# Fills spread over slots 24 to 54 with z in the bank of its x, and product pairs added on POOL in 18 of 64 slots

**Profiler page.** One profiled execution on the slowest core, in us unless ns is written; L12 is line 12 of the kernel. 1 busy time (PEld: TensorE's weight loads), 2 busy tenths in 40 slices (PEclk: granted clock), 3 DMA queues, 4 the chain that ended last, 5 costly groups with the idle time before them and its releaser, 6 DMA issues. The chain is left out here.

```text
span 4776.7 us, 37547 instructions
## 1 busy us (share of the span) xinstructions
PE 3991.7 (84%) x9232; PEld 1700.7 (36%) x9232; DVE 4298.0 (90%) x3568; ACT 2855.6 (60%) x5589; POOL 3521.1 (74%) x3194
## 2 busy tenths in 40 slices
PE   4678797978989798897978989797897978879676
PEld 1233343433334243343434334343343433334232
DVE  3499999899999999989999998989999999999995
ACT  1466666656665666666656666666666666666552
POOL 2286968778686786968778686886868778696784
PEclk8889898989999899998989999898998989999898
DMA  2302012120121212012121211212012120211200
GB/s 57 111 24 98 25 42 91 38 100 27 59 72 42 95 31 100 27 40 91 40 98 31 79 48 47 91 36 98 29 36 96 40 93 31 92 39 40 78 18 13
DMA packets 123337, 279.79 MB, mean 59 GB/s; under 512 B 20576, under 2 KB 20576, under 8 KB 123120
## 3 DMA queue, kind: packets, MB, share of 16 engines
q1 hardware_dynamic: 123120, 277.41, 17.6%
HBM read 242.72 MB, written 34.64 MB: 58 GB/s over the span
## 5 line engine op out<-in xcount | busy, mean ns | idle before, releaser
L491 POOL TENSOR_TENSOR bx<-u,b_all 128x1024 f32<-128x1024 f32 x1024 | 2412.4, 2360 | 709.6 <-DVE hs L1059 684.1
L1059 DVE TENSOR_TENSOR_SCAN hs<-hs,bx 128x1024 f32<-128x1024 f32 x1024 | 2343.1, 2288 | 229.8 <-ACT hs L619 149.8
L784 PE MATMUL ys<-prod,ident 128*128 128x512 f32 x4096 | 2011.7, 632 | 535.7 <-DVE zs L1019 452.7
L784 PEld LDWEIGHTS ys<-prod,ident 128*128 128x128 f32 x4096 | 798.1, 201 | 1608.4 <-issue 951.7
L619 ACT ACTIVATE hs<-dt,neg_a 128x512 f32<-128x512 f32 x2048 | 1331.6, 682 | 33.1 <-ACT states L615 0.2
L1036 DVE TENSOR_TENSOR prod<-hs,c_all 128x1024 f32<-128x1024 f32 x1024 | 1246.5, 1217 | 15.2
L615 ACT ACTIVATE states<-hs 128x2 f32<-128x2 f32 x1022 | 173.8, 170 | 1116.7 <-DVE prod L1036 1113.1
L748 PE MATMUL post_bank<-w_out,zs 128*128 128x512 f32 x1024 | 461.9, 594 | 13.7 <-DVE post_x L921 11.3
L748 PE MATMUL xb<-xnT,w_in 128*128 128x512 f32 x1024 | 464.2, 596 | 5.4 <-ACT zs L682 4.1
L748 PE MATMUL pre_bank<-xnT,w_in 128*128 128x512 f32 x1024 | 460.9, 593 | 2.1 <-ACT zs L682 2.1
L748 PE MATMUL post_bank<-ffn_wT,post_qT 128*128 128x512 f32 x512 | 273.7, 685 | 106.5 <-ACT post_qT L575 106.5
(11 more groups left out here) (120 smaller groups left out, 3524.8 us busy)
## 6 DMA issues: line engine op xcount, KB each, us to landing
w_in<-in_L_attn_W_in SPq DMA_DIRECT2D x256, 256.0 KB, 2.6
b_all<-params_d SPq DMA_DIRECT2D x128, 512.0 KB, 5.3
c_all<-params_d SPq DMA_DIRECT2D x128, 512.0 KB, 5.2
pre_x<-in_L_attn_x SPq DMA_DIRECT2D x64, 256.0 KB, 2.8
skip_d<-pre_l SPq DMA_DIRECT2D x64, 256.0 KB, 2.0
post_x<-skip_d SPq DMA_DIRECT2D x64, 256.0 KB, 2.7
out_dram<-post_x SPq DMA_DIRECT2D x64, 256.0 KB, 2.2
dt_raw<-params_d SPq DMA_DIRECT2D x16, 256.0 KB, 3.4
```

What stands on the lines that cost most here:

```text
L491: pool.tensor_tensor(bx[:, (m + 1) % 2, :, :], u[:, k % 2, :].rearrange("p (o t) -> p o t", o=1).to_broadcast((P, 2, BT)), b_all[:, 2 * q: ...
L784: ins = pe.matmul(ys[:, :], ident[:, :], prod[:, pair % PRODS, h, :], start=i + h == 0, stop=i + h == PAIRS)
L1059: dve.tensor_tensor_scan(hs[:, m % RING, :, :].rearrange("p h t -> p (h t)"), hs[:, m % RING, :, :].rearrange("p h t -> p (h t)"), bx[:, m ...
```

**Timings so far.**

| | before |
|---|---|
| median of 3 runs | 4778.97 us (4774.72 to 4779.82) |
| profiled execution, its own time | 4778.5 us |
| span of the profile | 4776.7 us |
| PE busy | 3991.7 us (84%) |
| DVE busy | 4298.0 us (90%) |
| ACT busy | 2855.6 us (60%) |
| POOL busy | 3521.1 us (74%) |
| mean granted TensorE clock | 0.924 |

**Task.**

```python
x = x + 0.5 * _L0_ffn_ref(_layernorm(x, axis=-1), L0_ffn_weight, L0_ffn_bias)
x = x + _L0_attn_ref(_layernorm(x, axis=-1), ...)
x = x + 0.5 * _L0_ffn_ref(_layernorm(x, axis=-1), L0_ffn_weight, L0_ffn_bias)
# _L0_ffn_ref: both operands rounded to an fp6 grid in blocks of 32, then xd @ wd.T + bias
# _L0_attn_ref:
xn = _rmsnorm(x, norm_w)
x_proj, z = jnp.split(xn @ W_in, 2, axis=-1)            # 1024 channels each
xc = _silu(_causal_depthwise_conv(x_proj, conv_w, conv_b))   # 4 taps
ssm_params = xc @ W_x                                   # dt_raw, Bp (16), Cp (16)
dt = jax.nn.softplus(dt_raw * w_dt + b_dt)
A_bar = jnp.exp(dt[..., None] * A)                      # 16 states per channel
Bx = dt[..., None] * Bp[:, :, None, :] * xc[..., None]
h = a * h + bx                                          # the scan over time
y = jnp.sum(h * c[:, None, :], axis=-1)
y = (y + xc * D_param) * _silu(z)
return y @ W_out + residual
```

**Modification.**

- The fills move from slots 28 to 50 to slots 24 to 54. To make room the feed-forward and norm ahead of them start four slots earlier (AHEAD from -11 to -15), and the tables of the SiLU steps follow. Chunk c's x and z now share a bank (`pre_bank` for odd chunks, else `xb`).
- In 18 of the 64 slots (`ADDED`, between slots 24 and 50) POOL adds the two units of a product in SBUF, and PE then multiplies only one unit by the identity.
- The first column of B goes through a small tensor in DRAM (`first_b_d`) to all partitions, in place of POOL's copy; at a block's start POOL carries the states in pair by pair (`carry_into_pair`) and so waits for one load of B at a time.
- On ACT, the decay of the first column stands one slot earlier and the reset of that column is a step of its own (`reset_column`), one slot later than the decay was. On PE, the sums of the fourth slot of each chunk stand behind the fills and post steps.

```diff
@@ -41,18 +41,18 @@
-AHEAD = -11
+AHEAD = -15
 X_LOAD, X_STATS, X_RSTD, X_QUANT, X_TRANS, X_EVAC, X_FFN, X_RES, X_RSTD2, X_NORM2, X_STORE, X_TRANS2, X_EVAC2 = (
...
-IN_SLOT = [28, 31, 34, 37, 40, 43, 46, 49, 29, 32, 35, 38, 41, 44, 47, 50]
+IN_SLOT = [24, 28, 31, 35, 38, 42, 45, 49, 29, 33, 36, 40, 43, 47, 50, 54]
 IN_TURN = [sorted(IN_SLOT).index(m) for m in IN_SLOT]
-SILU_SLOT = [38, 38, 38, 47, 47, 47, 53, 53]
-Z_SILU_SLOT = [8, 8, 15, 15, 15, 21, 21, 21]
+SILU_SLOT = [37, 37, 37, 47, 47, 47, 53, 53]
+Z_SILU_SLOT = [6, 6, 6, 11, 11, 11, 18, 18]
 PROJ_SLOT = [45, 46, 46, 48, 49, 50, 54, 54]
-W_SLOT = (0, 27)
+W_SLOT = (0, 23)
 PARAM_SLOT, DT_SLOT = 56, 59
@@ -62,6 +62,7 @@
 SUMS = [(-2,), (-1,), (), (0, 1), (2,), (3,), (4,), (5,)]
+ADDED = [m for m in range(24, 52) if m % PAIRS in (0, 1, 2, 5, 7)]
 GATE = 2
@@ -151,6 +152,7 @@
         params_d = nc.dram_tensor("params_d", [NP, BT], f32, kind="Internal").ap()
+        first_b_d = nc.dram_tensor("first_b_d", [NS, 1], f32, kind="Internal").ap()
         skip_d = nc.dram_tensor("skip_d", [SKIPS, TILES, P, DM], f32, kind="Internal").ap()
@@ -276,9 +280,9 @@
-        def in_bank(kind, c):
-            return xb if (kind == "x") == (c % 2 == 0) else pre.bank
+        def in_bank(c):
+            return pre.bank if c % 2 else xb
@@ -353,10 +357,17 @@
                         wait(sp, b_loaded[q], nb * 16)
+                    wait(sp, first_b_loaded, nb * 16)
+                    with nc.allow_non_contiguous_dma(reason="one column of sixteen rows"):
+                        sp.dma_start(first_b_d, params[1:1 + NS, 0:1]).then_inc(first_b_stored, 16)
                     sp.dma_start(params_d, params).then_inc(params_stored, 16)
...
                     sp.dma_start(dt_raw[:, :], params_d[0:1, :].to_broadcast((P, BT))).then_inc(dt_raw_loaded, 16)
+                    wait(sp, first_b_stored, (nb + 1) * 16)
+                    wait(sp, first_b_scaled, nb * CH)
+                    sp.dma_start(first_b[:, :], first_b_d.rearrange("n o -> o n").to_broadcast((P, NS)))\
+                        .then_inc(first_b_loaded, 16)
                 for q in range(PAIRS):
@@ -460,33 +471,40 @@
                 u0 = u[:, k % 2, 0:1]
-                if k == 0:
-                    for q in range(PAIRS):
-                        pool.wait_ge(b_loaded[q], (b + 1) * 16)
-                    wait(pool, state_in_b, g)
-                    pool.tensor_scalar(first_b[:, :], b_all[:, :, 0], 1.0, None, ALU.mult).then_inc(first_b_kept, 1)
                 pool.wait_ge(first_decay_ready, g + 1)
                 wait(pool, state_kept, (b - B_SZ) * SLOTS + (k + 1) * PAIRS)
-                wait(pool, state_in_b, g)
+                wait(pool, state_in_b, g + b * (PAIRS - 1) + (PAIRS - 1 if k else 0))
                 pool.tensor_tensor(kept_state[:, :], first_decay[:, :], states[:, b % B_SZ, k * NS:(k + 1) * NS],
...
                 pool.wait_ge(u_ready, g + 1)
-                pool.wait_ge(first_b_kept, b + 1)
+                pool.wait_ge(first_b_loaded, (b + 1) * 16)
                 pool.tensor_scalar(scaled_b[:, :], first_b[:, :], u0, None, ALU.mult).then_inc(first_b_scaled, 1)
...
                 pool.wait_ge(state_decayed, g + 1)
-                wait(pool, bx_ready, g * PAIRS)
-                pool.tensor_tensor(b_all[:, :, 0], scaled_b[:, :], kept_state[:, :], ALU.add).then_inc(state_in_b, 1)
+                if k:
+                    wait(pool, bx_ready, g * PAIRS)
+                    pool.tensor_tensor(b_all[:, :, 0], scaled_b[:, :], kept_state[:, :], ALU.add)\
+                        .then_inc(state_in_b, 1)
+            def carry_into_pair(b, q):
+                pool.wait_ge(b_loaded[q], (b + 1) * 16)
+                pool.tensor_tensor(b_all[:, 2 * q:2 * q + 2, 0], scaled_b[:, 2 * q:2 * q + 2],
+                                   kept_state[:, 2 * q:2 * q + 2], ALU.add).then_inc(state_in_b, 1)
...
                 n2 = b * SLOTS + m + 1
+                g = b * CH + (m + 1) // PAIRS
                 if q == 0:
-                    carry_in(b * CH + (m + 1) // PAIRS)
-                    pool.wait_ge(first_u_set, b * CH + (m + 1) // PAIRS + 1)
-                    pool.wait_ge(state_in_b, b * CH + (m + 1) // PAIRS + 1)
+                    carry_in(g)
+                    pool.wait_ge(first_u_set, g + 1)
+                if k == 0:
+                    carry_into_pair(g // CH, q)
+                if k == 0 or q == 0:
+                    pool.wait_ge(state_in_b, g + 1 + g // CH * (PAIRS - 1) + (PAIRS - 1 if k else q))
                 wait(pool, scanned, n2 - 1)
@@ -541,6 +559,10 @@
                     next_pair(b, m)
+                if scan and m - 1 in ADDED:
+                    pool.wait_ge(prod_ready, b * SLOTS + m)
+                    pool.tensor_add(prod[:, (m - 1) % PRODS, 0, :], prod[:, (m - 1) % PRODS, 0, :],
+                                    prod[:, (m - 1) % PRODS, 1, :]).then_inc(pair_added, 1)
                 k, q = divmod(m, PAIRS)
@@ -626,6 +648,10 @@
                     .then_inc(first_decay_ready, 1)
+            def reset_column(g):
+                k = g % CH
                 act.wait_ge(first_decay_ready, g + 1)
@@ -640,6 +666,7 @@
                     wait(act, params_stored, nb * 16)
+                    wait(act, first_b_stored, nb * 16)
                     evacuate(pre, nb * TILES + j)
@@ -662,7 +689,7 @@
                 for c in range(CH):
-                    g, bank = nb * CH + c, in_bank("x", c)
+                    g, bank = nb * CH + c, in_bank(c)
                     if m == IN_SLOT[c] + 1:
@@ -679,7 +706,7 @@
                         wait(act, out_proj, (nb - 1) * TILES)
-                        act.activation(zs[par % 2][:, c, :], in_bank("z", c)[:, :], ACT.Copy).then_inc(z_evacuated, 1)
+                        act.activation(zs[par % 2][:, c, :], in_bank(c)[:, :], ACT.Copy).then_inc(z_evacuated, 1)
                 if m in SILU_SLOT:
@@ -697,14 +724,18 @@
                 if pre_on and m == SLOTS - 1:
-                    first_column((b + 1) * CH)
+                    reset_column((b + 1) * CH)
+                if scan and k < CH - 1 and q == PAIRS - 1:
+                    reset_column(b * CH + k + 1)
                 if scan and m < SLOTS - 1 or pre_on and m == SLOTS - 1:
...
                         softplus_step(b, k + 1, step)
-                    if q == 6:
+                    if q == 5:
                         first_column(b * CH + k + 1)
+                if pre_on and m == SLOTS - 2:
+                    first_column((b + 1) * CH)
                 if scan and m in Z_SILU_SLOT:
@@ -756,17 +787,17 @@
                 _, kind, c = fill
-                if kind == "x":
-                    wait(pe, z_evacuated, nb * CH + c)
-                elif kind == "z" and c:
-                    wait(pe, conv_dve, (nb * CH + c) * CONV_STEPS)
+                if kind == "x" and c != 1:
+                    wait(pe, z_evacuated, nb * CH + max(c - 1, 0))
+                elif kind == "x":
+                    pe.wait_ge(xnT_ready, (nb + 1) * TILES)
                 elif kind == "z":
-                    pe.wait_ge(xnT_ready, (nb + 1) * TILES)
+                    pe.wait_ge(conv_dve, (nb * CH + c + 1) * CONV_STEPS)
                 else:
...
                     if i == 0:
-                        wait(pe, conv_dve, nb * CH * CONV_STEPS)
+                        wait(pe, z_evacuated, nb * CH)
                     else:
@@ -779,10 +810,14 @@
                     wait(pe, gate_dve, (b * CH + k) * 2)
-                pe.wait_ge(prod_ready, b * SLOTS + pair + 1)
-                for h in range(2):
+                added = pair in ADDED
+                if added:
+                    pe.wait_ge(pair_added, b * len(ADDED) + ADDED.index(pair) + 1)
+                else:
+                    pe.wait_ge(prod_ready, b * SLOTS + pair + 1)
+                for h in range(1 if added else 2):
                     ins = pe.matmul(ys[:, :], ident[:, :], prod[:, pair % PRODS, h, :], start=i + h == 0,
-                                    stop=i + h == PAIRS)
+                                    stop=i == PAIRS - 1 and (added or h == 1))
                 ins.then_inc(summed, 1)
@@ -804,7 +839,7 @@
                         pe.wait_ge(xnT_ready, (nb + 1) * TILES)
-                        products(in_bank(kind, c)[:, :], lambda kk: w_in[f % 2][:, kk, :], lambda kk: xnT[:, kk, :], KM,
+                        products(in_bank(c)[:, :], lambda kk: w_in[f % 2][:, kk, :], lambda kk: xnT[:, kk, :], KM,
                                  0, 1, in_proj)
@@ -841,13 +876,19 @@
                 k, q = divmod(m, PAIRS)
-                for pair in (k * PAIRS + i for i in SUMS[q]):
-                    if (scan if pair >= 0 else post_on):
-                        add_pair(b, pair)
+                def sums():
+                    for pair in (k * PAIRS + i for i in SUMS[q]):
+                        if (scan if pair >= 0 else post_on):
+                            add_pair(b, pair)
```

(10 more changed lines are left out.)

**Effect.** Faster: a run takes 0.68% less time than it did.

The changed kernel took 4745.78 us in the median of 4 runs (4742.97 to 4747.01) against 4778.13 us for the kernel before; the ratio is 0.9932 (95% interval 0.9915 to 0.995). It is faster by 0.7%, 32 us, where 184 were forecast; the time lies above the range.

A forecast was written before the change was run, and what follows sets the result against it. DVE was taken to set the pace, losing some 20 us a block, mostly where PE is full; 12 us gained a block over 15 or 16 blocks gives 180 to 190 us, hence 4594 us, range 4545 to 4680.

The forecast's parts named there:

- DVE at 98% busy over the whole block: DVE, whole block: as busy as in the stretch without fills, so a block takes 269.5 us, 14.5 less.
- 12 us a block gained: Whole block: 14.5 us less, counted as 12 for waits that remain; 15 or 16 blocks give 180 to 190 us.
- the scans' waits for decays go when PE has room in the fills: Fills: PE late, ACT waits, scans wait for decays; 70.4 of 105.2 us idle before scans in 7.4 blocks end with ACT.
- half of a pair in 18 slots: PE: a pair costs 1.86 us; half of it in 18 slots is 16.7 us a block taken off PE.
- The way given for a slower kernel: POOL's additions ahead of the next slot's inputs each delay a scan by 1.27 us, 366 us, about 4960 us; slower 0.06.
- some 85% busy in the fills: PE in the fills: the same fills spread over 31 slots instead of 23 leave it some 85% busy.
- POOL's load: POOL, per block: about 242 us in a block of some 270, still below DVE.
- its two terms, 217.5 and 23: POOL, per block: 217.49 us of work before, plus 18 additions of about 1.27 us, 23 us.
- The waits for loads of B at a block's start: Block's start: waiting for one load of B at a time should return 2 or 3 us more.

**Why the prediction was wrong.**

**The main cause.** The forecast was 4594 us and the kernel took 4745.8 us, above all because the change also moves PE's sums of two products, in the fourth slot of each chunk, behind the steps that stand in that slot beside the scan (a part of the output product by W_out, or a fill), and this costs some 102 us. The four product buffers come free only when PE has summed them; with 3.6 us or more of other work ahead of the sums DVE stands still before the next product, and DVE sets the kernel's pace. DVE's idle time before products rose from 15.2 to 145.8 us. With only this order undone the kernel took 4642.9 us, and the waits fell to 24.7 us; with this order alone put into the kernel before, that took 4879.4 us for 4779.4, with waits of 145.9 us. Of the 152 us between forecast and time, the order is 102 and the earlier start of the steps ahead of the fills some 25; with both undone 25 us are left (4619.5 us), which no run took apart.

**The step that failed** was to set DVE at 98% busy over the whole block once PE has room in the fills, with 12 us a block gained. In the block whose windows were read DVE was busy 265.97 of 283 us, 94%, and the mean block became 1.7 us shorter. The steps of the argument dealt with PE's load in the fills. But the sum had no term for where in PE's order the sums stand, though the diff shows that they were moved. The loss did not come where PE is full; the larger part came in slots 0 to 23 (waits before products up from 0.24 to 6.53 us a block, in slots 24 to 54 from 0.51 to 3.06), where PE was busy 78 of 100 us.

**What was right.** That the scans' waits for decays go when PE has room in the fills: DVE's idle time before scans that ends with ACT's decays fell from 149.8 to 12.6 us, and in slots 24 to 54 DVE's waits other than those before products fell from 12.7 to 1.2 us a block. PE's work in these slots fell by 15.3 us a block (139.8 to 124.5, mean of blocks 2 to 13), where half of a pair in 18 slots had been put at 16.7. The way given for a slower kernel, each of POOL's additions delaying a scan, did not happen: without them the kernel took 4836.5 us, 91 us more.

**What was off in size.** PE was to be some 85% busy in the fills; it was busy 117.8 of 127 us, 93%. Over the whole kernel PE's work fell by only 85 us (3991.7 to 3906.6), 5.3 us a block: its sums took 310 us less, but the product of the feed-forward ahead of the fills took 371 in place of 243 us and the output product 511 in place of 462, and the mean granted clock was 0.905 for 0.924. POOL's load was put at 242 us a block and came out at 242.1; its two terms, 217.5 and 23, add up to some 240, so the agreement to a tenth is luck. An early start of the steps ahead of the fills was taken to be free; it costs some 25 us (4745.8 to 4721.2 us with the old start, 4642.9 to 4619.5 us with the sums first as well), and part of it is seen as 2.0 us a block in which DVE waits for a block scale that POOL computes late. The waits for loads of B at a block's start were put at 2 or 3 us a block: with the first column of B taken through DRAM and the states carried in pair by pair, and nothing else of the change, a block is 1.9 us shorter and the first scan 7 us sooner, and that kernel took 4743.0 us, 38 us less than the kernel before beside it (4781.5). So this one small part equals the gain of the whole change. With order and early start both undone a block is 11.0 us shorter (285.26 to 274.21), where 12 were counted, and the kernel took 4619.5 us, within the range that was given.

**What stays open.** The rest of the waits with both undone, 8.3 us a block, was not taken apart by runs. The runs with the old start also have their fills in 26 slots and not 31, so the 25 us are the net of both; in these runs 69 to 71 us of the scans' waits for decays are back. Whether a fifth product buffer would have hidden the late sums was not tried, nor what the shared bank of x and z gives by itself.

**What to carry to other kernels.**

When a change takes load off an engine, also read from the diff what it does to that engine's order: for each step that is moved back, ask who waits for it and how many buffers lie between. A wait of an engine that does not set the pace costs nothing by itself: PE's wait for DVE's gate before the sums fell by some 290 us with the new order alone, most of it came back before the output product, and DVE, which sets the pace, lost 100 us. And when a change has several parts, take the trace after slot by slot against the trace before: gain and loss stood in different stretches and nearly hid each other in the total.

**What the runs showed of the hardware.**

**TensorE's clock made one of the waits longer.** At slot 19 PE had stood idle for 2.65 us, waiting for DVE's residual, and the eight matmul records of the output product then took 5.40 us; the same eight took 3.60 us at slot 3 of that block. The windows of the changed kernel around the two:

```profile
1970.00:1975.00 5.00, 5.00 (x9) 1.99 (x8) 3.74 (x4) 2.51 (x5) 4.51 (x11) 0.66 0.31 108
...
1897.00:1901.00 4.00, 4.00 (x10) 1.71 (x9) 2.49 (x2) 1.26 (x2) 3.84 (x5) 1.00 0.02 4
```

The granted clock is 0.66 in the one, a mean of the half level (1.2 GHz) and the full one (2.4 GHz), and full in the other. By the 1.8 us between them PE came later to the sums; they are over half of the 3.13 us that DVE then waited for its product. The Trainium skill ("TensorE: Matmul & The Clock Gate", What's actually happening) has the clock at one of these two levels, throttled unless activity releases it; the trace agrees with it, 0.66 right after the gap and 1.00 where PE had been at work just before.

**POOL's load did not slow DVE's scans, but some of DVE's additions and products in SBUF.** POOL's share rose from 74% to 82% and the mean scan stayed at 2287 ns (2288 before). DVE's product of dt and x, which reads two operands from SBUF, took 1.25 us once, while POOL was adding a bias from SBUF, and a median of 0.67 us else:

```profile
186.79 1.26 POOL L448 TENSOR_TENSOR pre_x<-pre_x,half_bias 128x512 f32<-128x512 f32 x1 [1.01 <-ACT pre_l L603]
187.35 1.25 DVE L1021 TENSOR_TENSOR u<-dt,xc_shared 128x512 f32<-128x512 f32 x1
```

The Trainium skill ("SBUF — State Buffer", Who interferes with whom) says that a DVE operation with both inputs in SBUF contends with what GpSimd reads there. This case agrees, and so do the scans and the products by C, which take one input from PSUM and kept their times. Another agrees too: DVE's addition of two parts of dt (both in SBUF) took 0.84 to 0.85 us in 14 of the changed kernel's 16 blocks, where it began some 0.3 us before the end of such a bias addition on POOL; in the kernel before its median was 0.67 us. There, in 15 blocks, POOL began to write its inputs for a scan 0.17 us after DVE's addition: DVE's kept its 0.67 us, and POOL's step took 2.71 to 2.72 us, where its median was 2.36. In these cases the one that began second took longer. No run here tests the rule by itself.
